# GpSimd's multiply at the head of its loop, masked ranks one iteration later, FFN rows behind the output projection

### Which function is being tuned?

```python
# x: (8, 1024, 256)
q = (x @ Wq + bq).reshape(B, T, 16, 16)
k, v = split((x @ Wdown + bdown) @ Wup + bup)       # 16 heads of 16 each
att = softmax(einsum('bthd,btgd->bthg', q, k) / 4)  # heads against heads, per token
x = layernorm(x + einsum('bthg,btgd->bthd', att, v) @ Wout + bout)

scores = einsum('bsd,d->bs', x, w_router)
top_scores, top_idx = top_k(scores, 512)            # per sequence
chosen = take(x, top_idx)
update = sigmoid(top_scores) * (gelu(chosen @ W1 + b1) @ W2 + b2)
out = layernorm(x.at[top_idx].add(update))
```

### Which lines change?

On GpSimd the product of tile i-1 goes to the head of the iteration, ahead of the reciprocal square root, the score, the scatters and the norms; the share of heads left to VectorE follows the moves of the iteration before. The variance on VectorE is formed one iteration later and right behind the weighted values. The ranks are taken in iteration T+6 (T+5 for the last two tiles). Ties are settled by a mask that TensorE adds to the transposed row, so the second VectorE instruction is gone. Each step turns two tiles' scores: the new one masked, the one before it unmasked. The score row lands in `psKV` and not in `psQ`. FFN rows stand behind the output projection, some hidden units stand ahead of the projections, ScalarE's order follows, and the plans of the batches shift.

```diff
...
-    RANK = 13
+    def compared_in(T):
+        return T + 6 if T < NT - 2 else T + 5
+    def ranked_in(b):
+        return compared_in(TB * b + TB - 1) + 1
...
-        r = TB * b + RANK
...
-        usual = {"route": r + 1, "scatter": slots(tiles, r + 1, 2), "load": r + 4, "apply": r + 5, "gate": r + 5, "turn": r + 6,
-                 "hidden": slots(hidden, r + 6, 2), "rows": slots(rows, r + 10, 1),
-                 "norm": {r + 13: rows[0:2], r + 15: rows[2:4]}, "put": slots(rows, r + 13, 1)}
+        p = {"route": r + 1, "scatter": slots(tiles, r + 1, 2), "load": r + 4, "apply": r + 5, "gate": r + 5, "turn": r + 6,
+             "hidden": slots(hidden, r + 6, 2), "rows": slots(rows, r + 10, 1), "square": slots(rows, r + 11, 1),
+             "norm": {r + 13: rows[0:2], r + 15: rows[2:4]}, "final": {r + 14: rows[0:2], r + 16: rows[2:4]},
+             "put": {r + 14: rows[0:1], r + 15: rows[1:2], r + 16: rows[2:4]}}
...
         if b == B - 2:
-            usual["scatter"] = slots(tiles, r + 1, 3)
-            usual["load"], usual["apply"], usual["gate"], usual["turn"] = r + 3, r + 3, r + 3, r + 4
-            usual["hidden"] = {r + 4: hidden[0:2], r + 5: hidden[2:3], r + 6: hidden[3:5], r + 7: hidden[5:6],
-                               r + 8: hidden[6:8]}
-            usual["rows"] = slots(rows, r + 9, 1)
-            usual["norm"] = usual["put"] = slots(rows, r + 10, 1)
+            p["scatter"], p["load"] = {r + 1: tiles[0:3], r + 2: tiles[3:]}, r + 2
+            p["apply"] = p["gate"] = p["turn"] = r + 4
+            p["hidden"] = {r + 5: hidden[0:2], r + 6: hidden[2:3], r + 7: hidden[3:5], r + 8: hidden[5:]}
+            p["rows"] = p["square"] = slots(rows, r + 9, 1)
+            p["norm"] = slots(rows, r + 10, 1)
+            p["final"] = p["put"] = {r + 10: rows[0:1], r + 11: rows[1:2], r + 12: rows[2:3], r + 14: rows[3:4]}
         if b == B - 1:
-            usual["scatter"], usual["load"], usual["apply"], usual["turn"] = {r + 1: tiles}, r + 1, r + 2, r + 3
-            usual["hidden"], usual["gate"], usual["rows"] = {r + 5: hidden}, r + 5, slots(rows, r + 6, 1)
-            usual["norm"] = usual["put"] = slots(rows, r + 7, 1)
-        return usual
+            p["scatter"], p["load"], p["apply"], p["turn"] = {r + 1: tiles}, r + 1, r + 4, r + 4
+            p["hidden"], p["gate"] = {r + 6: hidden}, r + 6
+            p["rows"] = p["square"] = slots(rows, r + 7, 1)
+            p["norm"] = p["final"] = p["put"] = slots(rows, r + 8, 1)
+        return p
...
     def hidden_early(i):
-        return i < NT and (i - RANK) % TB in (7 % TB, 9 % TB)
...
+        return i < NT and bool(due("hidden", i)) and (i - ranked_in(0)) % TB in (7 % TB, 9 % TB)
+    def due_compare(i):
+        return [T for T in range(NT) if compared_in(T) == i]
...
-        moves = len(due("scatter", i)) + len(due("put", i))
-        return H - max(0, min(moves, 4) - 1) - len(due_batch("route", i))
+        moves = len(due("scatter", i - 1)) + len(due("put", i - 1))
+        return H - max(0, min(moves, 4) - 1) - len(due_batch("route", i - 1))
...
-            def turn_score(i):
-                T = tile(i, 5)
-                if T is not None:
+            def turn_scores(i):
+                for T in due_compare(i):
+                    if T == 0:
+                        pe.wait_ge(hiding_ready, 2)
                     pe.wait_ge(score_ready, T + 1)
-                    wait(pe, q_copied, min(i, NT - 1) + 1)
+                    pe.wait_ge(lat_copied, min(i, NT - 1) + 1)
+                    pe.wait_ge(kv_copied, min(i, NT))
                     wait(pe, row_copied, T)
-                    pe.matmul(psQ[:, 384:512], row_sb[:, T % YR, SCORE:SCORE + 1].broadcast_to([P, P]), ident[:],
-                              start=True, stop=True, is_transpose=True).then_inc(row_made, 1)
+                    if T % TB:
+                        pe.matmul(psKV[:, 384:512], row_sb[:, (T - 1) % YR, SCORE:SCORE + 1].broadcast_to([P, P]),
+                                  ident[:], start=True, stop=True, is_transpose=True)
+                    pe.matmul(psKV[:, 256:384], row_sb[:, T % YR, SCORE:SCORE + 1].broadcast_to([P, P]), ident[:],
+                              start=True, stop=False, is_transpose=True)
+                    pe.matmul(psKV[:, 256:384], ident_b[:], hide_b[:], start=False, stop=True).then_inc(row_made, 1)
...
+            def count_beats(i):
+                for T in due_compare(i - 1):
+                    b, n = divmod(T, TB)
+                    pe.wait_ge(compared, T + 1)
+                    if n == 0:
+                        wait(pe, rank_ready, b)
+                        pe.matmul(psR[:, 0:TB], zeros_b[:], zeros_b[:, 0:TB], start=True, stop=False,
+                                  skip_group_check=True)
+                    for j in range(n + 1):
+                        mm = pe.matmul(psR[:, j:j + 1], beats[:, T % 2, (n - j) * P:(n - j + 1) * P], ones_col[:],
+                                       start=False, stop=(n == TB - 1), skip_group_check=True)
+                    mm.then_inc(summed, 1)
...
             for i in range(LASTS):
-                T = tile(i, 0)
-                if T is not None:
-                    project(T)
                 units = due("hidden", i)
                 if i < NT:
+                    if hidden_early(i):
+                        form_hidden(units)
+                    project(i)
                     turn(i)
-                if hidden_early(i):
-                    form_hidden(units)
-                form_rows(i)
-                if row_early(i):
-                    turn_score(i)
+                turn_scores(i)
+                if i >= NT:
+                    form_rows(i)
                 T = tile(i, 4)
                 if T is not None:
                     attention_out(T)
-                if not row_early(i):
-                    turn_score(i)
-                T = tile(i, 0)
-                if T is not None:
-                    project_values(T)
-                T = tile(i, 6)
-                if T is not None and T % TB:
-                    b, n = divmod(T, TB)
-                    pe.wait_ge(compared, T + 1)
-                    if n == 1:
-                        wait(pe, rank_ready, b)
-                        pe.matmul(psR[:, 0:TB], zeros_b[:], zeros_b[:, 0:TB], start=True, stop=False,
-                                  skip_group_check=True)
-                    for j in range(n):
-                        mm = pe.matmul(psR[:, j:j + 1], beats[:, T % 2, j * P:(j + 1) * P], ones_col[:],
-                                       start=False, stop=(n == TB - 1), skip_group_check=True)
-                    mm.then_inc(summed, 1)
-                ahead = hidden_ahead(i)
-                if ahead and not hidden_early(i):
-                    if i >= NT:
-                        turn(i)
-                    form_hidden(units[:ahead])
+                if i < NT:
+                    form_rows(i)
+                    project_values(i)
+                count_beats(i)
+                if i < NT and not hidden_early(i):
+                    form_hidden(units)
                 T = tile(i, 3)
                 if T is not None:
                     sum_values(T)
                 if i >= NT:
-                    if not ahead:
-                        turn(i)
-                    form_hidden(units[ahead:])
+                    turn(i)
+                    form_hidden(units)
...
+            act.wait_ge(consts_ready, 1)
+            nc.scalar.activation(hide_b[:], order_sb[:], ACT.Copy, scale=3e38).then_inc(hiding_ready, 1)
+            nc.scalar.activation(ident_b[:], ident[:], ACT.Copy).then_inc(hiding_ready, 1)
...
             def copy_row(i):
-                T = tile(i, 5)
-                if T is not None:
+                for T in due_compare(i):
                     act.wait_ge(row_made, T + 1)
-                    if T % TB == 0:
-                        wait(act, compared, T)
+                    wait(act, compared, T)
                     n = T % TB
-                    nc.scalar.activation(score_row[:, n * P:(n + 1) * P], psQ[:, 384:512], ACT.Copy
-                                         ).then_inc(row_copied, 1)
+                    width = 2 * P if n else P
+                    nc.scalar.activation(score_row[:, S - (n + 1) * P:S - (n + 1) * P + width],
+                                         psKV[:, 256:256 + width], ACT.Copy).then_inc(row_copied, 1)
...
             def dense_rows(i):
-                T = tile(i, 5)
+                T = tile(i, 6)
...
             def chosen_rows(i):
-                for b, s in due_square(i):
...
-                for b, s in due("norm", i):
+                for b, s in due("final", i):
...
             for i in range(LASTS):
                 T = tile(i, 2)
-                halfway = HALF if T is not None and i >= 4 else 0
                 copy_sums(i)
                 if i < NT:
-                    copy_projections(i)
```

(204 more changed lines are left out.)

4 lines of the change are left out of this document (removed).

### What does the profiler show before the change?

How to read it: one execution, slowest core, us unless ns; L and a number is a source line. 1 busy time by engine, 2 the same in 40 slices (tenths; PEclk the granted TensorE clock), 3 DMA queues, 4 the chain that set the end, 5 groups by cost and what they waited for, 6 DMA issues and landing times.

```text
span 859.2 us, 14805 instructions
## 1 busy us (share of the span) xinstructions
PE 752.2 (88%) x4363; PEld 587.6 (68%) x4363; DVE 754.1 (88%) x863; ACT 619.7 (72%) x2907; POOL 694.3 (81%) x361
## 2 busy tenths in 40 slices
PE   7777877688999999989999899989999899998983
PEld 4566776577667776777677776777677776775652
DVE  8999999899899999899999999999999999894000
ACT  2788776666887699768887688868887788775331
POOL 3678887988688899989989899989989998944513
PEclk9899889887999999999999999999999999999997
DMA  5000000110001111111011101110101111011100
GB/s 174 14 23 28 25 14 26 38 62 14 26 32 38 44 38 38 38 51 44 26 37 38 58 26 40 35 63 32 38 28 35 57 38 34 18 38 50 63 13 24
DMA packets 30328, 33.43 MB, mean 39 GB/s; under 512 B 4850, under 2 KB 27488, under 8 KB 30248
## 3 DMA queue, kind: packets, MB, share of 16 engines
q1 hardware_dynamic: 24874, 23.22, 8.3%
q0 software_dynamic: 4608, 8.48, 2.8%
q10 hardware_dynamic: 766, 0.79, 0.3%
HBM read 15.61 MB, written 21.10 MB: 43 GB/s over the span
## 4 chain that ended last, share of the span: by engine, by line
PE 24%; POOL 18%; DVE 18%; issue 11%; ACT 10%; POOLq 0%; DVEq 0%; ACTq 0%
POOL qk_prod L730 12%; DVE logits L832 10%; PE psF L397 10%; PE psO L420 6%; DVE pv_prod L852 5%; ACT expo L512 4%; POOL chosen_dram L703 2%; PE psQ L335 2%; ACT L512 2%; PE psF L410 2%; ACT hidT L493 1%; POOL out L738 1%; POOL row_sb L681 1%; PE psW L355 1%; DVE psD L843 1%
## 5 line engine op out<-in xcount | busy, mean ns | idle before, releaser
L730 POOL TENSOR_TENSOR qk_prod<-q_sb,kv_sb 128x4096 f32<-128x4096 f32 (+4 forms) x64 | 507.3, 7926 | 20.2 <-ACT kv_sb L539 20.1
L420 PE MATMUL psO<-ident,pv_prod 128*128 128x128 f32 x2048 | 266.9, 290 | 65.4 <-DVE pv_prod L852 65.1
L512 ACT ACTIVATE expo<-logits,neg_max 128x16 f32<-128x16 f32 x1024 | 299.3, 297 | 26.1 <-DVE neg_max L835 25.8
L420 PEld LDWEIGHTS psO<-ident,pv_prod 128*128 128x128 f32 x2048 | 245.5, 150 | 92.3 <-issue 75.6
L852 DVE TENSOR_TENSOR pv_prod<-psD,kv_sb 128x2048 f32<-128x2048 f32 x128 | 287.3, 2285 | 2.2
L832 DVE TENSOR_REDUCE logits<-qk_prod 128x256 f32<-128x4096 f32 x64 | 282.5, 4414 | 7.0 <-issue 6.3
L512 ACT ACTIVATION_READ_ACCUMULATOR expo<-logits,neg_max 128x1 f32 x1024 | 195.2, 191 | 0.0
L397 PE MATMUL psF<-chosenT,w_sb 128*128 128x512 f32 x256 | 116.5, 598 | 2.6 <-ACT hidT L493 1.5
L410 PE MATMUL psF<-w_sb,hidT 128*128 128x256 f32 x512 | 115.4, 379 | 0.0
L410 PEld LDWEIGHTS psF<-w_sb,hidT 128*128 128x128 f32 x512 | 94.8, 190 | 14.8
L681 POOL TENSOR_TENSOR row_sb<-var,minus_half 128x2 f32<-128x2 f32 x64 | 46.2, 722 | 54.4 <-DVE var L909 54.0
(11 more groups left out here) (116 smaller groups left out, 814.5 us busy)
## 6 DMA issues: line engine op xcount, KB each, us to landing
xT_sb<-xT SPq DMA_DIRECT2D x64, 128.0 KB, 2.0
out<-out_sb SPq DMA_DIRECT2D x64, 128.0 KB, 2.0
chosen_x<-chosen_dram SPq DMA_DIRECT2D x32, 130.0 KB, 2.5
w_sb<-W SPq DMA_DIRECT2D x2, 1024.0 KB, 6.3
chosen_dram<-row_sb,route POOLq DMA_INDIRECT x64, 2.3
out<-plus_sb,target POOLq DMA_INDIRECT x32, 2.5
wq_sb<-Wq ACTq DMA_DIRECT2D x1, 257.0 KB, 3.2
wout_sb<-Wout ACTq DMA_DIRECT2D x1, 256.0 KB, 4.8
```

Of the source, the lines that this page charges most:

```text
L420: mm = pe.matmul(psO[:, a * P:(a + 1) * P], pv_prod[:, g * D + a * P:g * D + (a + 1) * P], ident[:], start=(g == 0 and a == 0), stop=(g == ...
L512: e = nc.scalar.activation(expo[:, u, h * H:(h + 1) * H], logits[:, u, h * H:(h + 1) * H], ACT.Exp, bias=neg_max[:, u, h:h + 1], accum_out ...
L730: pool.tensor_tensor(products(T, 0, hp), heads(q_sb[:, T % QR, 0:hp * DH], 0, hp), keys(T, 0, hp), ALU.mult).then_inc(qk_pool, 1)
```

### What were the times without the change?

| | |
|---|---|
| median of 3 runs | 860.24 us (859.98 to 861.82) |
| profiled execution, its own time | 860.96 us |
| span in the profile | 859.2 us |
| TensorE busy | 752.2 us (88%) |
| VectorE busy | 754.1 us (88%) |
| GpSimd busy | 694.3 us (81%) |
| ScalarE busy | 619.7 us (72%) |
| chain that ended last, by engine | PE 24%, POOL 18%, DVE 18%, issue 11%, ACT 10% |

### Faster or slower?

New time over old: 0.983, so faster.

The changed kernel takes 846.07 us (median; before 860.11 us beside it). The ratio is 0.983, with a 95% interval from 0.981 to 0.985. The profiled execution took 846.0 us with a span of 844.2 us, 15.0 us less than before. Of its four executions three took 845.12 to 846.13 us and one 1535.22 us, which no trace here explains; the ratio goes by the three.

The account below looks back on a forecast made before the run. VectorE alone was to set the pace before FFN work, with VectorE, TensorE and GpSimd all nearly full later. The loop gains 14 us at most, the tail gives back 1 us: 860 less 13 is 847 us, range 835 to 861.

Parts of the forecast that it names:

- The removed comparison, forecast as 0.27 us a tile: On VectorE's chain: dropping the tie comparison removes 0.27 us a tile, 17 us of VectorE time over 64 tiles.
- The variance one iteration later: In FFN iterations, with the score row fetched early: VectorE should no longer wait for ScalarE's squares, 5.9 us in 306.
- TensorE takes over as the limit: Five stretches, 244 to 754 us: added TensorE work, about 2 us per 102 us, limits the gain to 2 us each.
- The loop up to the last tile's sums, forecast as 14 us at most: Gains of 2.3 us from 40 to 142 us, 1.5 us next, 2 us in each of five stretches: 14 us at most.
- The tail, forecast to give back 1 us: After the loop: the second last batch moves into existing TensorE gaps; its longer order gives back 1 us.
- GpSimd's order, forecast as worth nothing: On GpSimd: work is only reordered; the prediction gave this no time term.

### Why the time came out near the forecast, and where the forecast was wrong

**The main cause.** The time fell because VectorE lost the tie comparison and, in the same change, its variance no longer waits for ScalarE's squares; most of the gain needs both. The four equal sequences in the middle took 383.1 us before and 373.3 with the whole change. With only the comparison removed they took 381.6 us; with the new order but the comparison put back, 377.9; with the comparison gone but the variance back at its old place in the new order, 382.8. So removing the comparison alone is worth 1.5 us, the new order with the later variance alone 5.1, and both together 9.8. In whole kernels: with the comparison alone taken out 855.95 us, put back into the changed kernel 855.64, with the variance put back 858.53, and 846.07 with both parts of the change, against 860.11 to 861.6 before. The mechanism is in the waits: with the comparison alone gone, VectorE's waits for squares in those sequences rose from 6.5 to 12.1 us. Not run was the old order of the other engines with only these two parts changed, so that the two suffice is not shown.

The stretch where the FFN starts (tile 12 to 27) is another matter. It took 182.6 us before, 174.1 with the comparison put back, 174.2 with the variance put back and 172.0 with the whole change: most of its 10.6 us stays when either part is undone. The tail took 10.3 us back, so these two nearly cancel, and the 15.0 us between the two profiled executions are in effect the 2.8 us of the tiles ahead of the FFN, the 9.8 us of the four sequences and 2.3 us of the last tiles of the loop.

**The removed comparison, forecast as 0.27 us a tile.** The size was right: with nothing else changed, the nine tiles ahead of the FFN (tile 3 to 12) lost 2.4 us. That it counts where the FFN runs was true only because the variance moved too. The forecast listed both, but gave the variance no term of its own and did not see that each frees time that the other's wait would take.

**The variance one iteration later.** That the wait for squares would end was forecast and happened (5.9 us in 306, then none). With the variance put back the changed kernel lost 12.5 us, in a new order that also puts Gelu ahead of ScalarE's copies in some iterations.

**"TensorE takes over as the limit", 2 us for each stretch of 102 us.** This step failed. It took TensorE's matmul busy time of 95 in 102 us for work that fills the engine and laid 2 us on top, 16 us for all 64 tiles. TensorE's busy time grew by 1.0 us in the whole kernel. A sequence of 96.0 us before:

```profile
329.06:425.06 96.00, 89.35 (x547) 70.11 (x547) 92.26 (x104) 76.35 (x361) 88.25 (x44) 1.00 0.12 40
```

and the same sequence after, in 93.0 us:

```profile
315.83:408.81 92.98, 89.12 (x570) 71.17 (x569) 90.52 (x90) 77.83 (x360) 87.07 (x42) 1.00 0.13 41
```

The columns are length, then busy time and records of TensorE, its weight loads, VectorE, ScalarE and GpSimd. TensorE has 23 matmul records more and a little less busy time, so the added transposes and counts did not come on top of the old busy time. In the four sequences the weighted-value transposes fell from 123.56 to 118.91 us, and TensorE's idle time ahead of them, waiting for VectorE, from 20.9 to 1.9 us. The size came out near all the same: 2 us for each 102 is 7.5 us for the four sequences, and they gained 9.8. Of the waits that came back on VectorE, 2.2 us name ScalarE's exponents; what holds those was not tried. The Trainium skill (Perfetto Trace Analysis, Identifying the Most-Contended Engine) calls matmul busy time a poor measure of how near TensorE is to its limit and has one judge by weight-load busy time and the rate of arithmetic instead. This trace agrees as far as it goes: matmul busy time did not rise with the added records, and the weight loads did, from 70.11 of 96.0 us to 71.17 of 93.0. The same section names the engine of highest occupancy as the one to relieve first; VectorE was that engine, at 92.3 of 96.0 us, and yet taking 8.6 us of work from it alone in four sequences gained 1.5 us.

**The loop up to the last tile's sums, forecast as 14 us at most, gave 25.3 us.** The largest miss is the stretch where the FFN starts: 10.6 us. Part of that is no saving. Ranks come one iteration later, so two hidden units fewer fall into that stretch, 18.3 us of their matmuls in place of 21.8. What gave the rest was not tried.

**The tail, forecast to give back 1 us, gave back 10.3 us.** This step failed as well. The forecast took TensorE's idle time in the tail for gaps that the shifted work would fill. From the last tile's sums to the end TensorE was busy for 84.4 us in place of 76.0, and its idle time did not shrink (23.7 us, 21.8 before). Of the 8.4 us, about one row block more takes 3.6 us, and 3.3 us are two groups of matmuls at a lower granted clock. The growth lies ahead of the last sequence's hidden units: from the last sums to them it is 65.2 us, 53.1 before, and behind that 42.9 us, 44.7 before. One hole, and what followed it, in the changed kernel's tail:

```profile
744.66 0.27 PE L312 MATMUL psW<-bias_parts,ones_parts 128*128 128x257 bf16 x1
...
753.45 1.14 PE L354 MATMUL psW<-wout_sb,oT_sb 128*128 128x257 f32 x4 [3.23 <-ACT oT_sb L542]
...
764.66 3.68 PE L403 MATMUL psF<-chosenT,w_sb 128*128 128x512 f32 x8
```

The second last sequence's hidden units begin at 764.66, 28.6 us after the last sums. In the kernel before they began 6.9 us after them:

```profile
768.37 1.95 PE L397 MATMUL psF<-chosenT,w_sb 128*128 128x512 f32 x4 [1.17 <-issue]
```

Yet with those units one iteration earlier the changed kernel took 844.29 us, and the two intervals overlap. That run moved them by only some 3 us, to 25.4 us after the last sums, so it does not say what their old place would give; the last sequence's units, which the new plan also has one iteration later, were not moved. That the tail holds more work and some of it at a lower clock is shown by the trace; which shift of the plan costs how much stays open.

**GpSimd's order, forecast as worth nothing.** Right as far as it was run: with the multiply behind the powers and scatters again in all but the last two products, and powers one iteration later, the changed kernel took 846.13 us. Where a power waited for a variance of its own iteration with the multiply behind it, on the last tile of another run, GpSimd waited 9.2 us and VectorE's sum 12.6 us. So with the later variance either the multiply goes first or the powers move too.

So 847 us was near the 846.07 us measured by luck: two terms, the loop and the tail, were off by 11 and 9 us in opposite directions.

### What carries over to other kernels?

In this software pipeline with three nearly full engines, taking work from the fullest gained little while one of its instructions waited for another engine in the same iteration. Look for such a wait, move it an iteration away as well, and price the two together. Before crediting a loop with a gain, cut both traces at the same tile and look at the tail: work put off comes back there. A busy share of over 90% in matmul records was no floor to add to here.

### What was not expected of the hardware?

- The tie comparison has records of 344 ns and 83 ns, but held VectorE for 0.27 us from start to start: the next record begins before the last one ends. Durations summed from records overstate what a removal gives.
- TensorE's granted clock fell in the changed kernel's tail. After it had waited 3.23 us for the copied sums, the 32 transposes of one tile took 5.35 us where others took 3.69; the clock granted from 755 to 760 us was 0.66 of full speed on average, so a part of it at the lower of the two levels (1.2 and 2.4 GHz). The same happened from 796 to 800 us, after a wait of 2.01 us for rows that ScalarE scales: the granted clock was 0.57, and a row block took 5.30 us where others took 3.62. The kernel before was granted full speed in its tail until 846 us, when its matmuls were over.

```profile
755.00:760.00 5.00, 5.00 (x31) 5.00 (x32) 3.06 (x5) 3.52 (x12) 2.40 (x6) 0.66 0.10 31
...
796.00:800.00 4.00, 4.00 (x13) 3.25 (x12) 0.00 (x0) 1.08 (x2) 0.41 (x1) 0.57 0.09 33
```
